# A constant row moved from a TensorE product in the mixer to VectorE's initial rows, in a graph layer kernel

### What does this kernel compute?

```python
xn = _layernorm(x)                                   # (x - mean) * rstd
t1 = 0.9 * (gcn(xn, W1) + b1) + 0.1 * xn             # gcn: degree-normed sum over edges and the row itself
t2 = 0.9 * (gcn(t1, W2) + b2) + 0.1 * t1
x  = x + t2 + (out * gate) @ Wproj + bproj
x  = x + ffn(_layernorm(x))
```

### What was edited?

The constant row is added to the initial rows in the `k_` stage, where VectorE now makes all four rows, each with a two-input operation whose second input is `c_row`. The mean's term moves to the mixer, as the bias of ScalarE's `own`. The product with `ones` and the setup of its operand are gone, and `dd_all` holds the scaled mean terms beside the squared degrees, so that its copy per tile has 8 numbers in place of 4.

```diff
 # k_ stage, VectorE, per tile
-                    for r in DVE_ROWS:
-                        last = v.tensor_scalar(xb[a.b][:, r, :], xt[a.u][:, r, 0:D], roots[a.u][:, ROWS + r:ROWS + r + 1],
-                                               roots[a.u][:, 2 * ROWS + r:2 * ROWS + r + 1], ALU.mult, ALU.add)
-                    last.then_inc(xb1_r, 1)
+                    for r in range(ROWS):
+                        last = v.scalar_tensor_tensor(xb[a.b][:, r, :], xt[a.u][:, r, 0:D], roots[a.u][:, ROWS + r:ROWS + r + 1],
+                                                      c_row[:, :], ALU.mult, ALU.add)
+                    last.then_inc(xb_r, 1)
...
 # k_ stage, once, ahead of the walk
-                v.tensor_scalar(st_all[:, :, 2 * ROWS:3 * ROWS], st_all[:, :, 2 * ROWS:3 * ROWS], KEEP * KEEP, None, ALU.mult)
+                v.tensor_scalar(dd_all[:, :, ROWS:2 * ROWS], st_all[:, :, 2 * ROWS:3 * ROWS], KEEP * KEEP, None, ALU.mult)
...
 # k_ stage, ScalarE, per tile
-                    for r in ACT_ROWS:
-                        last = a_.activation(xb[a.b][:, r, :], xt[a.u][:, r, 0:D], ACT.Identity,
-                                             bias=roots[a.u][:, 2 * ROWS + r:2 * ROWS + r + 1], scale=roots[a.u][:, ROWS + r:ROWS + r + 1])
-                    last.then_inc(xb0_r, 1)
...
-                    base(a.ahead(1))
...
 # mixer, TensorE, per half of a tile
-                    te.matmul(pZ[:, half, :], ones[:, :], c_parts[:, :, :].rearrange("p a n -> p (a n)"), start=True, stop=False)
                     for r in (2 * half, 2 * half + 1):
-                        last = product(te, halves(pZ)[:, r, :], rows_of(parts, r), whole(wproj_s), False, r % 2 == 1)
+                        last = product(te, halves(pZ)[:, r, :], rows_of(parts, r), whole(wproj_s), True, True)
...
 # mixer, ScalarE, per half of a tile
                     for r in (2 * half, 2 * half + 1):
-                        last = a_.activation(own[a.b][:, r, :], h1[a.u][:, r, 0:D], ACT.Copy, scale=dd[a.u][:, r:r + 1])
+                        last = a_.activation(own[a.b][:, r, :], h1[a.u][:, r, 0:D], ACT.Identity, bias=dd[a.u][:, ROWS + r:ROWS + r + 1],
+                                             scale=dd[a.u][:, r:r + 1])
```

More of the change, by code:

```diff
@@ L156, in build_gps @@
         ones = sb("ones", [P, P], f32r)
-        c_parts, e_parts = (sb(n, [P, 2, D], f32r) for n in ("c_parts", "e_parts"))
+        e_parts, c_row = sb("e_parts", [P, 2, D], f32r), sb("c_row", [P, D])
         bg2c, h_col = sb("bg2c", [P, 2]), sb("h_col", [P, 1])
@@ L162, in build_gps @@
         gsum = sb("gsum", [P, 2, D + 1])
-        info_all, dv_all, dd_all, st_all, std_all = sb("info_all", [P, TILES, INFO]), sb("dv_all", [P, TILES, ROWS]), sb("dd_all", [P, TILES, ROWS]), sb("st_all", [P, TILES, 3 * ROWS]), sb("std_all", [P, TILES, ROWS])
+        info_all, dv_all, dd_all, st_all, std_all = sb("info_all", [P, TILES, INFO]), sb("dv_all", [P, TILES, ROWS]), sb("dd_all", [P, TILES, 2 * ROWS]), sb("st_all", [P, TILES, 3 * ROWS]), sb("std_all", [P, TILES, ROWS])
         carried_pool = carried_dve = sem("carried")
@@ L230, in build_gps @@
             s_row = sb0("s_row", [P, D])
-            rows2 = [sb0(n, [P, D]) for n in ("c_row", "e_row")]
-            c_row, e_row = rows2
-            row_hi, row_lo = ring0("row_hi", 2, [P, D], f32r), ring0("row_lo", 2, [P, D])
+            e_row, e_hi, e_lo = sb0("e_row", [P, D]), sb0("e_hi", [P, D], f32r), sb0("e_lo", [P, D])
             w1_last, w2_last, wqk_last, wg1_last, lng_last = (sb0(f"{n}_last", [P, w]) for n, w in (
@@ L445, in _ @@
                 dve.wait_ge(tail_in, 32)
-                v.tensor_tensor(dd_all[:, :, :], dv_all[:, :, :], dv_all[:, :, :], ALU.mult)
+                v.tensor_tensor(dd_all[:, :, 0:ROWS], dv_all[:, :, :], dv_all[:, :, :], ALU.mult)
                 dve.wait_ge(setup_pe, 1)
@@ L471, in _ @@
                 v.tensor_scalar(ones[:, :], zeros[:, 0:P], ident[:, 0:1], ident[:, 1:2], ALU.add, ALU.add)
-                for n in range(2):
-                    last = v.tensor_copy(row_hi[n][:, :], rows2[n][:, :])
-                ch.link(last)
+                ch.link(v.tensor_copy(e_hi[:, :], e_row[:, :]))
                 ch.now()
-                for n in range(2):
-                    last = v.tensor_tensor(row_lo[n][:, :], rows2[n][:, :], row_hi[n][:, :].bitcast(f32), ALU.subtract)
-                ch.link(last)
+                ch.link(v.tensor_tensor(e_lo[:, :], e_row[:, :], e_hi[:, :].bitcast(f32), ALU.subtract))
                 ch.now()
-                for n in range(2):
-                    last = v.tensor_scalar(row_lo[n][:, :], row_lo[n][:, :], ident[:, 1:2], None, ALU.mult)
-                ch.link(last)
+                ch.link(v.tensor_scalar(e_lo[:, :], e_lo[:, :], ident[:, 1:2], None, ALU.mult))
                 ch.now()
                 ch.end()
-                for n, parts in enumerate((c_parts, e_parts)):
-                    for r in range(2):
-                        v.scalar_tensor_tensor(parts[:, r, :], row_hi[n][:, :].bitcast(f32), ident[:, 0:1], row_lo[n][:, :], ALU.mult, ALU.add)
+                for r in range(2):
+                    v.scalar_tensor_tensor(e_parts[:, r, :], e_hi[:, :].bitcast(f32), ident[:, 0:1], e_lo[:, :], ALU.mult, ALU.add)
             @block.tensor
@@ L817, in build_gps @@
             roots, last_rstd = ring2("roots", 4, [P, 3 * ROWS]), sb2("last_rstd", [P, ROWS])
-            ACT_ROWS, DVE_ROWS = (0, 1), (2, 3)
             xTh, xTl = ring2("xTh", 2, [P, 2, TILE], f32r), ring2("xTl", 2, [P, 2, TILE], f32r)
@@ L833, in build_gps @@
             tile_out, g_in = sems("k_tile_out", 2), sems("k_g_in", 4)
-            hi_r, lo_r, xb0_r, xb1_r, st_r = sem("k_hi_r"), sem("k_lo_r"), sem("k_xb0_r"), sem("k_xb1_r"), sem("k_st_r")
+            hi_r, lo_r, xb_r, st_r = sem("k_hi_r"), sem("k_lo_r"), sem("k_xb_r"), sem("k_st_r")
             k_p, max_steps, max_r, e_r, eT_p, en_r, g_p, g_r = (sem(n) for n in (
@@ L849, in load_tile @@
                         sp.dma_start(drow[a.u][:, :], piece.rearrange("(a n) -> a n", a=1).partition_broadcast(P)).then_inc(x_in[a.u], 16)
-                        after(sp, xb0_r, a.t - 3)
-                        after(sp, xb1_r, a.t - 3)
+                        after(sp, xb_r, a.t - 3)
                         after(sp, g_p, a.t - 3)
@@ L860, in store @@
                         sp.wait_ge(tile_out[1 - a.b], 16 * (TILES // 2))
-                    sp.wait_ge(xb0_r, a.t + 1)
-                    sp.wait_ge(xb1_r, a.t + 1)
+                    sp.wait_ge(xb_r, a.t + 1)
                     sp.dma_start(tile_rows(agg2_d, a.t), flat(xb[a.b])).then_inc(tile_out[a.b], 16)
@@ L897, in of_roots @@
                         return
-                    after(pool, xb0_r, a.t - 3)
-                    after(pool, xb1_r, a.t - 3)
+                    after(pool, xb_r, a.t - 3)
                     after(pool, g_p, a.t - 3)
@@ L1144, in _ @@
                 first_of_messages(At(0, 0))
-                base(At(0, 0))
                 first_parts(At(0, 1))
@@ L1154, in build_gps @@
             xTh, xTl = ring3("xTh", 2, [P, 2, TILE], f32r), ring3("xTl", 2, [P, 2, TILE], f32r)
-            hscale, h1, dd = ring3("hscale", 4, [P, TILE]), ring3("h1", 4, [P, ROWS, HW]), ring3("dd", 4, [P, ROWS])
+            hscale, h1, dd = ring3("hscale", 4, [P, TILE]), ring3("h1", 4, [P, ROWS, HW]), ring3("dd", 4, [P, 2 * ROWS])
             hpre, hid, hid_s = sb3("hpre", [P, TILE]), sb3("hid", [P, TILE]), sb3("hid_s", [P, TILE], f32r)
```

### Where does the old version spend its time?

How to read it: one execution, slowest core, us unless ns; L and a number is a source line. 1 busy time by engine, 2 the same in 40 slices (tenths; PEclk the granted TensorE clock), 3 DMA queues, 4 the chain that set the end, 5 groups by cost and what they waited for, 6 DMA issues and landing times. The chain is left out here.

```text
span 3156.7 us, 66759 instructions
## 1 busy us (share of the span) xinstructions
PE 3019.9 (96%) x16330; PEld 2567.1 (81%) x16330; DVE 2668.2 (85%) x6859; ACT 2310.4 (73%) x4221; POOL 2253.1 (71%) x2678
## 2 busy tenths in 40 slices
PE   7959999999799999999988999999999979999999
PEld 4548888888688888888876888888888868888888
DVE  8979999999688878778767888888888869999997
ACT  0037777777577777777766888888888858888887
POOL 0037776777677778778766777777777748888887
PEclk9979999999899999999998999999999989999999
DMA  1049999999799999999978999999999957888885
GB/s 56 0 146 330 328 330 329 325 329 330 279 264 275 274 265 266 269 268 262 265 197 249 275 269 270 271 271 270 269 269 275 267 185 269 280 279 278 278 278 200
DMA packets 351014, 819.73 MB, mean 260 GB/s; under 512 B 46784, under 2 KB 174653, under 8 KB 350967
## 3 DMA queue, kind: packets, MB, share of 16 engines
q1 hardware_dynamic: 269431, 714.66, 65.8%
q0 software_dynamic: 81536, 104.53, 18.9%
HBM read 455.60 MB, written 363.42 MB: 259 GB/s over the span
## 5 line engine op out<-in xcount | busy, mean ns | idle before, releaser
L1255 POOL DMA_INDIRECT agg_d<-m_comb,m_rowi x196 | 318.4, 1625 | 145.3 <-DMA agg_d<-m_comb,m_rowi 55.1
L610 POOL TENSOR_TENSOR g_roots<-g_ve,minus_half 128x8 f32<-128x8 f32 x98 | 187.3, 1911 | 328.5 <-DVE g_ve L687 328.5
L916 POOL DMA_INDIRECT h_d<-k_comb,k_rowi x196 | 315.1, 1608 | 121.5 <-issue 45.1
L1593 POOL TENSOR_TENSOR f_x2b<-f_x,ffnb_row 128x256 f32<-128x256 f32 x392 | 358.2, 943 | 56.9 <-issue 32.1
L1047 PE MATMUL k_pG<-k_xt,k_en 128*128 128x257 f32 x1568 | 361.3, 382 | 10.3 <-ACT k_en L1127 9.7
L1689 PE MATMUL f_pA<-wabsT,f_absx 128*128 128x256 f32 x1568 | 370.2, 379 | 0.0
L1047 PEld LDWEIGHTS k_pG<-k_xt,k_en 128*128 128x128 f32 x1568 | 293.0, 189 | 71.1 <-ACT k_en L1127 17.8
L1689 PEld LDWEIGHTS f_pA<-wabsT,f_absx 128*128 128x128 f32 x1568 | 297.7, 190 | 41.4
L207 PE MATMUL g_pPQ<-wpq_hi,g_xTh 128*128 128x512 f32 x784 | 317.2, 405 | 0.0
L207 PE MATMUL g_pPQ<-wpq_hi,g_xTl 128*128 128x512 f32 x784 | 308.9, 394 | 0.0
L207 PE MATMUL g_pPQ<-wpq_lo,g_xTh 128*128 128x512 f32 x784 | 306.3, 391 | 0.0
(11 more groups left out here) (275 smaller groups left out, 9622.2 us busy)
## 6 DMA issues: line engine op xcount, KB each, us to landing
h_d<-g_h SPq DMA_DIRECT2D x98, 528.0 KB, 4.3
m_h<-h_d SPq DMA_DIRECT2D x98, 528.0 KB, 5.9
g_xt<-in_x SPq DMA_DIRECT2D x98, 512.0 KB, 6.0
xT_d<-g_xTf SPq DMA_DIRECT2D x98, 512.0 KB, 6.7
q_d<-g_qs SPq DMA_DIRECT2D x98, 512.0 KB, 4.5
k_xTf<-xT_d SPq DMA_DIRECT2D x98, 512.0 KB
k_xt<-in_x SPq DMA_DIRECT2D x98, 512.0 KB
agg_d<-k_xb SPq DMA_DIRECT2D x98, 512.0 KB, 5.5
```

The source lines that it names most:

```text
L610: pool.tensor_tensor(roots[a.u][:, 0:2 * ROWS], ve[a.u][:, :], minus_half[:, :], ALU.pow).then_inc(root_r, 1)
L916: pool.indirect_dma_start(h1_d[:, :], where, comb[a.b][:, c, :], None, compute_op=ALU.add).then_inc(scattered, 16)
L1255: pool.indirect_dma_start(agg2_d[:, :], where, comb[a.b][:, c, :], None, compute_op=ALU.add).then_inc(scattered, 16)
L1593: last = pool.tensor_tensor(x2b[a.b][:, r, :], x2[a.u][:, r, :], ffnb_row[:, :], ALU.add)
```

### How fast was the old version?

| | before |
|---|---|
| median of three runs (lowest, highest) | 3165.91 us (3160.71, 3169.16) |
| profiled execution: its time, its span | 3158.85 us, 3156.7 us |
| mean granted TensorE clock | 0.981 |
| 800 to 1550 us (`k_`): busy PE, DVE, ACT, POOL, in us | 723.84, 588.50, 555.77, 573.16 |
| 1700 to 2450 us (`m_`): busy PE, DVE, ACT, POOL, in us | 750.00, 637.15, 631.22, 590.26 |
| the same two stretches: busy share of the DMA engines | 0.94, 0.96 |

### Did it help?

Run time went up by 0.64%.

The change makes the kernel slower: 3183.99 us (six runs, 3176.13 to 3189.01) against 3161.04 us (six runs, 3149.13 to 3169.16), a ratio of 1.0064 with a 95% interval of 1.0049 to 1.0080. The profiled execution took 3185.91 us, its span 3184.2 us, at a mean granted TensorE clock of 0.981 as before.

What follows compares the result with a forecast made beforehand. It took TensorE to pace the mixer, then a ScalarE-VectorE loop nearly as long. Mixer -2 to +8 us, second layer's stage -5 to +5 and setup some -2 gave 3160 us, no change, range 3133 to 3182.

Steps and rivals of the forecast that it cites:

- the 45 us which leave TensorE: Mixer: the two removed products with the constant row, 2 x 0.23 us in each of 98 tiles; not expected to come back.
- a loop through ScalarE and VectorE: Mixer: gate, gated product, hidden layer, message factors, messages, own rows, edge sums, gate again; to pace tiles at 9.0 to 9.1 us.
- the own rows' bias: Mixer: ScalarE's rows go from 499 ns towards 601 ns; two lie in the loop, so +0.2 us a tile.
- the loop's slack: Mixer: estimated 0.1 to 0.2 us a tile, from the gate's 0.09 us idle and 0.1 us overlap of ScalarE's starts.
- Setup: Before the layers: expected to lose some 2 us.
- this fits, barely: Second layer's stage: VectorE's added 1.0 us a tile goes into its 1.26 us wait for the key product.
- ScalarE's wait for a scatter to land: Second layer's stage: ScalarE loses about 1.1 us of work a tile but waits there anyway; -5 to +5 us allowed.

### Why was the prediction wrong?

**The time.** The prediction was 3160 us, in a range of 3133 to 3182, with no change as the likeliest outcome; the kernel took 3183.99 us, 23 us more than before. The prediction's own terms add up to -9 to +11 us, or 3157 to 3177 from the 3166 us then known, so its 3160 lay below their middle of 3167.

**The mixer: right in its mechanism, 1.4 us outside its range.** The prediction said that the 45 us which leave TensorE would not come back, since a loop through ScalarE and VectorE runs almost as long and gets 0.2 us longer by the own rows' bias, and it gave -2 to +8 us. The mixer took 876.4 us in place of 879.8, -3.4 us. The gate's wait for TensorE went from 7.1 us to none, and an own row from 499 to 592 ns. With the bias alone taken out, the mixer fell to 857.7 us; so the loop's slack was 0.23 us a tile, a little above the estimated 0.1 to 0.2, and the bias took 0.19 of it. The Trainium skill, page "ScalarE: Activation LUTs", section "What ACT_TABLE_LOAD costs", says that each operand of one number per partition adds about 93 ns to an activation, and that activations in a row overlap by about as much; 592 - 499 = 93 ns agrees, and a pair of own rows is busy for 1.08 us (180.1 us in 166 pairs), an overlap of 0.10 us.

**Setup: right.** Some 2 us were to go; the first layer's loads start 1.5 us earlier.

**The second layer's stage: wrong.** The prediction gave it -5 to +5 us, because VectorE's added 1.0 us a tile fits into the 1.26 us that VectorE waits for the key product. It went from 785.1 to 810.8 us, +25.7 of the 27.5 us by which the profiled span grew; the others are -1.5 us in setup, +5.4 us in the first layer, -3.4 us in the mixer and +1.3 us in the rest. The failed step is "this fits, barely". VectorE did fit: it still waits 0.31 us a tile. What the step left out is what others get from VectorE and when. ScalarE's wait for a scatter to land was named in the prediction, and taken for a place where nothing more could be lost; it was part of the pace itself.

**What happened in its place.** This is the main cause of the longer time: the loop of GpSimd's edge-sum scatters, which paces most of this stage, took 8.41 us a tile in place of 8.20 (1000 to 1600 us). In each tile the next scatter starts when the last one has landed (0.87 us after that at the soonest) or when GpSimd's own program (scatters, gathers, copies) is through, whichever is later. Moving the rows to two-input operations on VectorE touched both.

- GpSimd's program. GpSimd was busy for 7.04 us a tile in place of 6.41: its three small copies went from 0.72 to 1.05 us, and its two gathers from 2.60 to 2.88 us. For the copy beside the rows the second input is the reason: with one-input operations of the same length it took 206 ns in place of 363. Why the gathers grew is not shown. Before, 11 of 74 tiles were back to back on GpSimd, at 7.84 us; with the change 36 of 71, at 8.30 us.
- The store. VectorE finishes the initial rows later, so their store to memory, and the loads behind it, start 7.43 us after a tile's first scatter in place of 6.59. In the changed kernel the scatters landed no later for it on average, 3.72 us after their issue against 3.68.

Runs with one or both of these, by the stage's length:

| | GpSimd busy in a tile | stage |
|---|---|---|
| kernel before | 6.41 us | 785.1 us |
| kernel before, only the store held back until VectorE's next step, and with it the loads behind it | 6.43 us | 805.4 us |
| changed kernel, rows made earlier, so that the store starts as early as before (6.53 us) | 6.99 us | 805.2 us |
| changed kernel | 7.04 us | 810.8 us |
| changed kernel, rows made earlier, by one-input operations, and one of GpSimd's copies left out | 6.49 us | 794.5 us |

So the late store is enough to cost 20 us without any other part of the change, and with the store early again the changed kernel still lost 20 us, of which relieving GpSimd gave back 11. Neither can be called the main one of the two: together they cost 26 us. In the last run the kernel took 3166.58 us, with VectorE as busy as in the changed kernel and ScalarE without its rows. So neither VectorE's time as such nor ScalarE's missing rows can be more than the 9 us that are left to 785.1. Two runs that tried to relieve GpSimd with the store late, by leaving out a copy or by one-input operations of the same length, took 814.8 and 818.2 us; they left GpSimd at 6.97 and 7.04 us, since its other copies and its gathers got longer, and so say little about GpSimd's share.

**What stays open.** The 5.4 us of the first layer's stage, whose code the change does not touch: the stage was about as much longer in every run built on the changed kernel, and not in the run of the kernel before with the store held back. The traces show where: from 500 us on, where TensorE has no idle time and a granted clock of 1.00 before and after, it starts the layer's products 0.233 us apart in place of 0.229, and a tile takes 6.46 us in place of 6.42, in all of those runs; none tells why. The 9 us of the second layer's stage: about half of them lie in its first 20 tiles. Why a later store makes landings uneven is not shown either, nor whether it is the store or the loads behind it, as they move together: that the scatters share the transfer engines with the store and the loads (busy share 0.94 to 0.96 there) is an explanation that fits, and was not measured by itself. GpSimd's longer program with nothing else of the change was not run.

### What carries over to other kernels?

An engine's idle time tells what fits into it, not what may move with it: before adding work to an engine with slack, follow what it releases (here a store, and the loads that stand behind it in the same queue's program) and ask what those will meet. Where two chains take turns as the pace, undoing one shows little; test both together before a theory is dropped. And see in the trace whether an experiment did what it was made for: two runs meant to relieve an engine left it as busy as it was (6.97 and 7.04 us a tile against 7.04). A wait that "ends by a transfer" on an engine with time to spare can still be the pace, if what stands behind it in that engine's program feeds the bottleneck.

### What did the runs show of the hardware that was not expected?

A store and loads of 1.09 MB in all (512, 512 and 64 KB), started about 0.7 us later in a tile of 8.2 us, made a stage of 98 tiles 20 us longer, although the same bytes moved and the engines did the same work: the accumulating scatters' landings moved little on average (3.68 to 3.83 us after the issue), but those beyond 4.2 us went from 9 of 74 to 34 of 71.

Three copies of 4 to 12 numbers per partition on GpSimd went from 0.72 to 1.05 us in a tile when VectorE's operations beside them had a second SBUF input. The kernel before shows it too: its 4-number copy takes 322 ns in the 23 tiles where it meets VectorE's two-input row comparison and 202 ns in the other 63. An indirect gather went from 1300 to 1438 ns, while the issue of a scatter stayed at 1.61 us.
